# A graph layer with a mixture of experts on one core: TensorE's signals moved from its products to drains

## The chip, the cores and the metric

One Trainium2 chip, of which the kernel uses 1 core. The metric is the device time of one execution in microseconds (us); lower is better. "Before" is the median of 3 runs.

## What is computed

```python
xn = layernorm(x)                                     # 12500 nodes x 256
neighbor = segment_sum(w * xn[src], dst)              # 212500 edges: gather, weigh, add by node
gnn = l2norm(leaky(xn @ W1.T + b1 + (neighbor + neighbor * xn) @ W2.T + b2))
q, k, v = split(xn @ w_qkv + b_qkv)                   # 8 heads of 32, layernorm of k and v
mix = gelu((q @ (k.T @ v / N) + xn) @ w1 + b1) @ w2 + b2 + xn
x = x + gnn + mix
h = layernorm(x)                                      # then 8 experts, the likeliest one for each node,
y = relu(h @ w1[e] + b1[e]) @ w2[e] + b2[e]           # capacity 1.25 * 12500 / 8, hidden width 1024
out = x + y * prob[e]                                 # rows over the capacity get no y
```

All of it is in f32. `src` and `dst` are sorted by `dst`.

## The kernel before

The kernel is written engine by engine, with semaphores set and waited for by hand. A plan made ahead of the build (`side`, `enters`, `e_place`, lines 384 to 523) gives every piece of work a *place*; each engine's program runs through the places in order and does its share of each.

- **Start** (to about 128 us). The rows of `x` are loaded, normalised and stored as `xn`.
- **Pairs.** There are 208 places with a *pair* each: 8 chunks of 128 edges. GpSimd (POOL) issues one indirect DMA for each chunk, which gathers 128 rows of `xn` (`gather_rows`, line 826). The rows of the first 8 pairs come from an earlier, separate gather. The buffer `rows_sb` holds 24 chunks, that is 3 pairs, so the gathers of a pair wait for the products of the pair three before it (`pair_mm`, line 823).
- **Beside the pairs**, TensorE does in places 8 to 49 the ticks of the attention's `k.T @ v` (`kv_step`, lines 928 to 943, 102 ticks, 2 or 3 to a place), in places 50 to 52 the folding of weights (`fold_step`), and from place 53 on the dense products of each of the 98 tiles of 128 nodes (`c_step`, lines 981, 992 to 996, 1005), small products for the routing (`small_products`, lines 1024 to 1046) and, from about 1000 us on, the experts in *units* of two tiles (`unit_tick`: transposes at line 1064, first products at line 1075, second products at line 1094).
- **Tail.** Behind the last pair (place 207, about 2260 us) the rest of the units is done, which is bound to no gather of rows.

Each of TensorE's steps has the same form: some waits (`pe.wait_ge`), then products, of which the last carries `then_inc` on a semaphore. ScalarE, VectorE, POOL and the queues of DMAs wait for these semaphores. TensorE's program has no wait for its own products: it goes on to the next step at once. Where a step's waits are met already, its weight loads and products follow those of the step before without a gap. For instance, the pair's products in short:

```python
m = pe.matmul(psum[0][...], s_sb[...], rows_sb[...], ...)   # eight of them
m.then_inc(pair_mm, 1)                                       # the last one signals
```

Of the kernel before, what the change touches and what calls it, by code (L numbers as in the profile page):

```python
# [33 lines left out]
def build(nc, x, src, dst, weight, dst_grouped, gnn_w1t, gnn_b1, gnn_w2t, gnn_b2,  # L34
# [7 lines left out]
    PAIRS = GROUPS // SIDE  # L42
# [28 lines left out]
    with ctx:  # L71
# [420 lines left out]
        e_place, time, p = [], 0.0, FIRST_C  # L492
# [389 lines left out]
        def tensor_program(pe):  # L882
# [12 lines left out]
            def multiply_pair(p):  # L895
                pe.wait_ge(s_built, p + 1)
                if p < EARLY_PAIRS:
                    pe.wait_ge(early_normed, PC * (p + 1))
                else:
                    for q in (2 * p, 2 * p + 1):  # L900
                        pe.wait_ge(row_ld[q % len(row_ld)], row_value(q))
                if p >= 1:
                    pe.wait_ge(pair_copied, p)
                for j in range(GROUP):
                    for i in range(SIDE):
                        c = (SIDE * p + i) * GROUP + j
                        m = pe.matmul(psum[0][i * COLS:i * COLS + WIN, 0:D], s_sb[:, p % S_SLOTS, i * GROUP + j, :],  # L907
                                      early_row(c) if p < EARLY_PAIRS else rows_sb[:, c % ROW_SLOTS, :],
                                      start=j == 0, stop=j == GROUP - 1, tile_position=(0, i * COLS))
                m.then_inc(pair_mm, 1)  # L910

            def turn_pair(p):
                pe.wait_ge(pair_copied, p + 1)
                if p:
                    pe.wait_ge(grp_added, SIDE * p)
                for h in range(H):
                    m = pe.transpose(psum[7][:, h * P:h * P + SPAN], sums[:, p % SUM_SLOTS, h * P:(h + 1) * P],  # L917
                                     ident[0:SPAN, 0:SPAN])
                m.then_inc(pair_turned, 1)

# [26 lines left out]
            def fold_step(i):  # L947
                if i == 1:
                    pe.wait_ge(fold_kv, 1)
                    pe.wait_ge(wld2, 16 * 11)  # L950
                    for h in range(H):
                        m = pe.matmul(psum[2 + h][:, 0:D + 1], kv_bd[:, h, :], wqt_sb[:, h, :], start=True, stop=True)
                    m.then_inc(fold_q, 1)
                elif i == 2:
                    pe.wait_ge(fold_p, 1)
                    for i in range(H):
                        for h in range(H):
                            pe.matmul(psum[4 + i][:, 0:D], pt_sb[:, h, i * P:(i + 1) * P], w1m_sb[:, h, :],
                                      start=h == 0, stop=h == H - 1)
                    for i in range(H):  # L960
                        for h in range(H):
                            m = pe.matmul(psum[2 + i][:, 0:1], w1m_sb[:, h, i * P:(i + 1) * P], pt_sb[:, h, D:D + 1],
                                          start=h == 0, stop=h == H - 1)
                    m.then_inc(fold_w, 1)

            hidden_tiles, turned_tiles = [0], [0]

            def c_step(t, s):
                r, par = rows(t), t % 2
                if s == 1:  # L970
# [8 lines left out]
                    for f in range(H):  # L979
                        for h in range(H):  # L980
                            m = pe.matmul(psum[2][:, f * P:f * P + r], weff[:, h, f * P:(f + 1) * P],  # L981
                                          c_xnt[:, t % XS, h, 0:r], start=h == 0, stop=h == H - 1)
                    m.then_inc(c_h_mm, 1)
                elif s == 3:
# [10 lines left out]
                    for h in range(H):  # L995
                        m = pe.matmul(gnn, c_s[:, par, h, 0:r], w2g_sb[:, h, :], start=False, stop=h == H - 1)  # L996
                    m.then_inc(c_mm, 1)
                elif s == 7:
                    pe.wait_ge(c_h2, t + 1)
                    if t >= 1:  # L1000
                        pe.wait_ge(c_copied, t)
                    pe.wait_ge(c_gelu, H * hidden_tiles[0])
                    turned_tiles[0] = t + 1
                    for h in range(H):
                        m = pe.transpose(psum[2][:, D + h * P:D + h * P + r], c_out[0:r, t % OS, 0, h * P:(h + 1) * P], ident[0:r, 0:r])
                    m.then_inc(c_turned, 1)

# [3 lines left out]
            def small_products(p):  # L1011
# [7 lines left out]
                for kind, k in steps:  # L1019
# [22 lines left out]
                    else:  # L1042
                        n = tiles_after(k) - tiles_after(k - 1)
                        pe.wait_ge(q_selected, queue_value(k))
                        for i, v in enumerate((tab[:, 0:P], tab[:, P:2 * P], e_wide)):
                            m = pe.matmul(small[:, SLOT_AT + i * n:SLOT_AT + (i + 1) * n], v, sel[:, 0:n],
                                          start=True, stop=True)
                m.then_inc(small_mm, 1)

            def unit_tick(n):  # L1050
                k, j = e_ticks[n]
                bank = psum[x_bank[n]]
                if k < K:
                    if x_before[n] is not None:
# [5 lines left out]
                    if j == 0:  # L1060
                        pe.wait_ge(xs_ld[k % 2], gathered(k))
                        for i in range(size(k)):
                            for h in range(H):
                                m = pe.transpose(bank[:, (i * H + h) * P:(i * H + h + 1) * P],  # L1064
                                                 xs[:, k % 2 * UNIT_TILES + i, h * P:(h + 1) * P], ident[:, :])
                        m.then_inc(x_turned, 1)
                    else:
# [4 lines left out]
                        for i in range(per_tick(k)):  # L1072
                            f = per_tick(k) * (j - 1) + i
                            for h in range(H):
                                m = pe.matmul(bank[:, i * tokens:(i + 1) * tokens], w1_sb[k % 2][:, h, f * P:(f + 1) * P],  # L1075
                                              xt[:, k % 2, h, 0:tokens], start=h == 0, stop=h == H - 1)
                        m.then_inc(l1_mm, 1)

# [12 lines left out]
                for f in range(per_tick(k) * (j - 1), per_tick(k) * j):  # L1091
                    tiles = range(size(k))
                    for i in tiles if f < FC - 1 else reversed(tiles):
                        m = pe.matmul(bank[:, i * D:(i + 1) * D], hid[:, f, i * P:(i + 1) * P], w2_sb[k % 2][:, f, :],  # L1094
                                      start=f == 0 and i == 0, stop=f == FC - 1 and i == 0)
                m.then_inc(l2_mm, 1)

            def side_step(kind, k):
                if kind == "kv":
# [3 lines left out]
                    if m is not None:  # L1103
                        m.then_inc(kv_ticked, 1)
                elif kind == "fold":
# [824 lines left out]
```

## Time and profile before

| | |
|---|---|
| median of 3 runs | 2611.72 us (2609.54 to 2616.43) |
| the profiled execution | 2612.35 us |
| its span, first to last instruction | 2610.1 us |
| TensorE's products (PE) busy | 2044.4 us, 78% of the span |
| TensorE's weight loads (PEld) busy | 1577.3 us, 60% |
| VectorE, ScalarE busy | 1450.1 us (56%), 1001.1 us (38%) |
| POOL busy | 1885.5 us, 72% |
| mean granted clock of TensorE | 0.891 of full speed |

The span is that of the trace; the execution's own time is 2.25 us longer. PE counts the time in which a product is under way by the trace, from its start to a modelled end; products overlap, so consecutive rows begin before the one ahead has ended. PEld is the loading of weights, which overlaps the products. The granted clock has two levels, 1.2 and 2.4 GHz, shown as 0.5 and 1.0.

### The profile page before, as it was taken

To read this page: it belongs to the slowest core of one execution; us is meant where nothing else is said; L and a number is where in the kernel's file an instruction comes from. 1 tells how busy PE (TensorE), PEld (TensorE's weight loads), DVE (VectorE), ACT (ScalarE), POOL (GpSimd) and SP (SyncE) were. 2 spreads that over 40 slices of the span, in tenths; PEclk is the share of its full clock that TensorE was granted. 3 is DMA by queue.
4 is the path that set the end of the run, shared out by engine and by line. 5 is a ranking of instruction groups with operands and counts; after the bars stand their busy time and mean duration, and the time that the engine had idled before them with its cause. 6 is when DMAs were issued, how large, how long until landed. Compare 5 with 4: busy or idle time off the path is not lost. (4 is left out here: it accounts for less than half of the span.)

```text
span 2610.1 us, 40884 instructions
## 1 busy us (share of the span) xinstructions
PE 2044.4 (78%) x12294; PEld 1577.3 (60%) x12294; DVE 1450.1 (56%) x4979; ACT 1001.1 (38%) x2306; POOL 1885.5 (72%) x1891
## 2 busy tenths in 40 slices
PE   0079999965677779989898898867865876977988
PEld 0035655533566557777677776646654665767887
DVE  6765555543577767875556555545544654552223
ACT  4643333311444445444444433323432433422333
POOL 7377777777777777777777777777777777537664
PEclk9979999986888879999999998878877888889999
DMA  9755666544566676777677676566555646659997
GB/s 343 254 161 167 175 171 169 168 131 144 174 182 182 178 245 200 224 225 224 221 233 238 211 234 195 174 209 192 178 184 187 216 147 204 204 146 261 319 353 245
DMA packets 284658, 539.64 MB, mean 207 GB/s; under 512 B 50717, under 2 KB 201229, under 8 KB 266415
## 3 DMA queue, kind: packets, MB, share of 16 engines
q0 software_dynamic: 100032, 242.92, 32.6%
q1 hardware_dynamic: 154017, 255.66, 29.2%
q10 hardware_dynamic: 30390, 38.41, 4.1%
q8 instruction: 103, 1.69, 0.3%
q14 instruction: 116, 0.95, 0.1%
HBM read 466.16 MB, written 73.48 MB: 207 GB/s over the span
## 5 line engine op out<-in xcount | busy, mean ns | idle before, releaser
L826 POOL DMA_INDIRECT rows_sb<-xn_scratch,src_sb x1600 | 1545.5, 966 | 526.7 <-issue 520.1
L907 PE MATMUL bank<-rows_sb,s_sb 128*24 128x256 f32 x3200 | 244.8, 429 | 314.0 <-DMA rows_sb<-xn_scratch,src_sb 303.7
L1075 PE MATMUL bank<-acc 128*128 128x256 f32 (+1 forms) x2112 | 426.0, 356 | 26.1 <-issue 26.1
L1094 PE MATMUL bank<-acc 128*128 128x256 f32 x1680 | 412.0, 390 | 9.9 <-DVE acc L1583 9.9
L1075 PEld LDWEIGHTS bank<-acc 128*128 128x128 f32 x2112 | 355.7, 204 | 62.7 <-issue 27.6
L1817 ACT ACTIVATE acc<-bank,acc 128x256 f32<-128x256 f32 (+1 forms) x528 | 192.1, 428 | 455.9 <-PE bank L1075 455.8
L1094 PEld LDWEIGHTS bank<-acc 128*128 128x128 f32 x1680 | 323.7, 198 | 53.8 <-issue 6.5
L1350 DVE TENSOR_TENSOR acc<-acc,bank 128x48 f32 x832 | 170.7, 205 | 284.9 <-PE bank L917 179.4
L907 PEld LDWEIGHTS bank<-rows_sb,s_sb 128*24 128x24 f32 x3200 | 91.2, 109 | 393.1 <-issue 354.0
L1742 ACT COPY sums<-bank 120x256 f32<-120x256 f32 x208 | 76.5, 368 | 439.5 <-PE bank L907 439.3
L1773 ACT ACT_TABLE_LOAD x95 | 121.9, 1283 | 188.0 <-PE bank L996 187.1
L937 PE MATMUL bank<-arena 128*128 128x512 f32 x392 | 188.2, 603 | 0.0
L841 POOL DMA_INDIRECT acc<-h_scratch,gat_i x105 | 103.1, 982 | 84.4 <-PE bank L1064 39.4
L981 PE MATMUL bank<-arena,weff 128*128 128x128 f32 (+1 forms) x784 | 134.4, 327 | 33.4 <-ACT arena L1797 33.3
L981 PEld LDWEIGHTS bank<-arena,weff 128*128 128x128 f32 x784 | 123.8, 234 | 50.9 <-issue 48.0
L1589 DVE TENSOR_TENSOR acc<-acc 128x512 int32<-128x512 f32 (+1 forms) x66 | 38.6, 585 | 189.7 <-ACT acc L1824 185.2
L1426 DVE TENSOR_TENSOR arena<-bank,bias_sb 128x256 f32<-128x256 f32 x98 | 41.3, 422 | 184.2 <-PE bank L996 183.9
L860 POOL DMA_INDIRECT out_dram<-rows_sb,sca_i x64 | 102.9, 1607 | 38.2 <-issue 19.4
L992 PE MATMUL bank<-w2m_sb,arena 128*128 128x256 f32 x392 | 123.1, 445 | 0.4 <-DVE arena L1431 0.4
L1757 ACT ACTIVATE arena<-bank 128x512 f32<-128x512 f32 x98 | 58.5, 597 | 156.9 <-PE bank L928 154.3
L994 PE MATMUL bank<-w1g_sb,arena 128*128 128x256 f32 x392 | 113.6, 417 | 0.0
L937 PEld LDWEIGHTS bank<-arena 128*128 128x128 f32 x392 | 76.1, 194 | 53.0 <-issue 48.6
(228 smaller groups left out, 3437.2 us busy)
## 6 DMA issues: line engine op xcount, KB each, us to landing
acc<-ffn_first_in SPq DMA_DIRECT2D x66, 1028.0 KB
acc<-ffn_w_in SPq DMA_DIRECT2D x66, 1024.0 KB
rows_sb<-xn_scratch,src_sb POOLq DMA_INDIRECT x1600
arena<-xn_scratch SPq DMA_DIRECT2D x194, 128.0 KB, 3.1
xnt_scratch<-arena SPq DMA_DIRECT2D x97, 128.0 KB, 2.1
arena<-xnt_scratch SPq DMA_DIRECT2D x97, 128.0 KB
arena<-x_in SPq DMA_DIRECT2D x97, 128.0 KB
h_scratch<-arena ACTq DMA_DIRECT2D x97, 128.0 KB
```

What stands on the lines that cost most here:

```text
L826: pool.indirect_dma_start(out=rows_sb[:, c % ROW_SLOTS, :], out_offset=None, in_=xn_d, in_offset=bass.IndirectOffsetOnAxis(ap=src_sb[:, c: ...
L841: pool.indirect_dma_start(out=xs[:, k % 2 * UNIT_TILES + i, :], out_offset=None, in_=h2_d[0:tokens, :], in_offset=bass.IndirectOffsetOnAxi ...
L907: m = pe.matmul(psum[0][i * COLS:i * COLS + WIN, 0:D], s_sb[:, p % S_SLOTS, i * GROUP + j, :], early_row(c) if p < EARLY_PAIRS else rows_s ...
L937: m = pe.matmul(kv[0:r, :], xnt[:, t % R1, h, 0:r], wkv_sb[:, h, :], start=False, stop=h == H - 1)
L981: m = pe.matmul(psum[2][:, f * P:f * P + r], weff[:, h, f * P:(f + 1) * P], c_xnt[:, t % XS, h, 0:r], start=h == 0, stop=h == H - 1)
L992: pe.matmul(mix, c_hid[:, par, f, 0:r], w2m_sb[:, f, :], start=f == 0, stop=f == H - 1)
L994: pe.matmul(gnn, c_xnt[:, t % XS, h, 0:r], w1g_sb[:, h, :], start=h == 0, stop=False)
L1075: m = pe.matmul(bank[:, i * tokens:(i + 1) * tokens], w1_sb[k % 2][:, h, f * P:(f + 1) * P], xt[:, k % 2, h, 0:tokens], start=h == 0, stop ...
L1094: m = pe.matmul(bank[:, i * D:(i + 1) * D], hid[:, f, i * P:(i + 1) * P], w2_sb[k % 2][:, f, :], start=f == 0 and i == 0, stop=f == FC - 1 ...
L1350: dve.tensor_tensor(win, win, turned[:, :, i * COLS:i * COLS + WIN], ALU.add).then_inc(grp_added, 1)
L1773: act.activation(c_hid[:, par, f, 0:r], psum[2][:, f * P:f * P + r], ACT.Gelu, bias=beff[:, f:f + 1]).then_inc(c_gelu, 1)
L1817: act.activation(hid[:, f, 0:tokens], bank[:, i * tokens:(i + 1) * tokens], ACT.Relu, bias=b1_sb[k % 2][:, f:f + 1]).then_inc(l1_relu, 1)
```

## The change

Every `then_inc` of TensorE between the flag at the start and the tail is taken off the last product and put on a `pe.drain()` issued behind it. A drain is an instruction of TensorE's queue without operands; the semaphore is incremented by it. No product, wait, buffer or order is changed, and no other engine's program. The expert units' steps whose place lies behind the last pair (`e_place[n] >= PAIRS`) keep their signal on the product.

The changed program of TensorE has 1,263 such drains: 208 behind the products of a pair, 208 behind a turn, 102 behind the ticks of `kv_step`, 2 in `fold_step`, 98 each at the three signals of `c_step`, 135 behind small products, and in `unit_tick` 35 behind transposes, 140 behind first products and 139 behind second ones. By the place in which they stand, counted in the built program, 185 fall to pairs that start between 128 and 530 us of the profile before, 240 to those between 530 and 1000 us, 423 between 1000 and 1600 us, and 412 from 1600 us on (of which 25 stand behind the products of the last pair).

```diff
--- before.py
+++ after.py
@@ -907,7 +907,7 @@
                         m = pe.matmul(psum[0][i * COLS:i * COLS + WIN, 0:D], s_sb[:, p % S_SLOTS, i * GROUP + j, :],
                                       early_row(c) if p < EARLY_PAIRS else rows_sb[:, c % ROW_SLOTS, :],
                                       start=j == 0, stop=j == GROUP - 1, tile_position=(0, i * COLS))
-                m.then_inc(pair_mm, 1)
+                pe.drain().then_inc(pair_mm, 1)
 
             def turn_pair(p):
                 pe.wait_ge(pair_copied, p + 1)
@@ -916,7 +916,7 @@
                 for h in range(H):
                     m = pe.transpose(psum[7][:, h * P:h * P + SPAN], sums[:, p % SUM_SLOTS, h * P:(h + 1) * P],
                                      ident[0:SPAN, 0:SPAN])
-                m.then_inc(pair_turned, 1)
+                pe.drain().then_inc(pair_turned, 1)
 
             def kv_step(t, s):
                 r, par = rows(t), t % 2
@@ -950,7 +950,7 @@
                     pe.wait_ge(wld2, 16 * 11)
                     for h in range(H):
                         m = pe.matmul(psum[2 + h][:, 0:D + 1], kv_bd[:, h, :], wqt_sb[:, h, :], start=True, stop=True)
-                    m.then_inc(fold_q, 1)
+                    pe.drain().then_inc(fold_q, 1)
                 elif i == 2:
                     pe.wait_ge(fold_p, 1)
                     for i in range(H):
@@ -961,7 +961,7 @@
                         for h in range(H):
                             m = pe.matmul(psum[2 + i][:, 0:1], w1m_sb[:, h, i * P:(i + 1) * P], pt_sb[:, h, D:D + 1],
                                           start=h == 0, stop=h == H - 1)
-                    m.then_inc(fold_w, 1)
+                    pe.drain().then_inc(fold_w, 1)
 
             hidden_tiles, turned_tiles = [0], [0]
 
@@ -980,7 +980,7 @@
                         for h in range(H):
                             m = pe.matmul(psum[2][:, f * P:f * P + r], weff[:, h, f * P:(f + 1) * P],
                                           c_xnt[:, t % XS, h, 0:r], start=h == 0, stop=h == H - 1)
-                    m.then_inc(c_h_mm, 1)
+                    pe.drain().then_inc(c_h_mm, 1)
                 elif s == 3:
                     mix, gnn = psum[3][0:r, 0:D], psum[3][0:r, D:2 * D]
                     pe.wait_ge(c_gelu, H * (t + 1))
@@ -994,7 +994,7 @@
                         pe.matmul(gnn, c_xnt[:, t % XS, h, 0:r], w1g_sb[:, h, :], start=h == 0, stop=False)
                     for h in range(H):
                         m = pe.matmul(gnn, c_s[:, par, h, 0:r], w2g_sb[:, h, :], start=False, stop=h == H - 1)
-                    m.then_inc(c_mm, 1)
+                    pe.drain().then_inc(c_mm, 1)
                 elif s == 7:
                     pe.wait_ge(c_h2, t + 1)
                     if t >= 1:
@@ -1003,7 +1003,7 @@
                     turned_tiles[0] = t + 1
                     for h in range(H):
                         m = pe.transpose(psum[2][:, D + h * P:D + h * P + r], c_out[0:r, t % OS, 0, h * P:(h + 1) * P], ident[0:r, 0:r])
-                    m.then_inc(c_turned, 1)
+                    pe.drain().then_inc(c_turned, 1)
 
 
             small_groups = [0]
@@ -1045,11 +1045,12 @@
                         for i, v in enumerate((tab[:, 0:P], tab[:, P:2 * P], e_wide)):
                             m = pe.matmul(small[:, SLOT_AT + i * n:SLOT_AT + (i + 1) * n], v, sel[:, 0:n],
                                           start=True, stop=True)
-                m.then_inc(small_mm, 1)
+                pe.drain().then_inc(small_mm, 1)
 
             def unit_tick(n):
                 k, j = e_ticks[n]
                 bank = psum[x_bank[n]]
+                behind_gathers = e_place[n] >= PAIRS
                 if k < K:
                     if x_before[n] is not None:
                         k0, j0 = e_ticks[x_before[n]]
@@ -1063,7 +1064,7 @@
                             for h in range(H):
                                 m = pe.transpose(bank[:, (i * H + h) * P:(i * H + h + 1) * P],
                                                  xs[:, k % 2 * UNIT_TILES + i, h * P:(h + 1) * P], ident[:, :])
-                        m.then_inc(x_turned, 1)
+                        (m if behind_gathers else pe.drain()).then_inc(x_turned, 1)
                     else:
                         if j == 1:
                             pe.wait_ge(w1_ld[k % 2], 16 * (k // 2 + 1))
@@ -1074,7 +1075,7 @@
                             for h in range(H):
                                 m = pe.matmul(bank[:, i * tokens:(i + 1) * tokens], w1_sb[k % 2][:, h, f * P:(f + 1) * P],
                                               xt[:, k % 2, h, 0:tokens], start=h == 0, stop=h == H - 1)
-                        m.then_inc(l1_mm, 1)
+                        (m if behind_gathers else pe.drain()).then_inc(l1_mm, 1)
 
                 if n == 0:
                     return
@@ -1093,7 +1094,7 @@
                     for i in tiles if f < FC - 1 else reversed(tiles):
                         m = pe.matmul(bank[:, i * D:(i + 1) * D], hid[:, f, i * P:(i + 1) * P], w2_sb[k % 2][:, f, :],
                                       start=f == 0 and i == 0, stop=f == FC - 1 and i == 0)
-                m.then_inc(l2_mm, 1)
+                (m if behind_gathers else pe.drain()).then_inc(l2_mm, 1)
 
             def side_step(kind, k):
                 if kind == "kv":
@@ -1101,7 +1102,7 @@
                     for t, s in kv_steps(k, (5, 2, 1)):
                         m = kv_step(t, s)
                     if m is not None:
-                        m.then_inc(kv_ticked, 1)
+                        pe.drain().then_inc(kv_ticked, 1)
                 elif kind == "fold":
                     fold_step(k)
                 elif kind == "early":
```

## Rows read from the trace of the kernel before

**Rows 1.** The page: costliest groups (line engine op, xcount | busy, mean ns | idle before)

```profile
L826 POOL DMA_INDIRECT rows_sb<-xn_scratch,src_sb x1600 | 1545.5, 966 | 526.7 <-issue 520.1
L907 PE MATMUL bank<-rows_sb,s_sb 128*24 128x256 f32 x3200 | 244.8, 429 | 314.0 <-DMA rows_sb<-xn_scratch,src_sb 303.7
```

**Rows 2.** Timeline of POOL from 1000 us: start, duration, [idle before]

```profile
1000.21 0.95 POOL L826 DMA_INDIRECT rows_sb<-xn_scratch,src_sb  x1 [0.30 <-issue]
1001.47 0.95 POOL L826 DMA_INDIRECT rows_sb<-xn_scratch,src_sb  x1 [0.30 <-issue]
```

**Rows 3.** Line 826 (POOL's gathers of neighbour rows): why POOL sat idle before them

```profile
L826 POOL DMA_INDIRECT rows_sb<-xn_scratch,src_sb x1600: 949/953/1421, 125.6 to 2249.3; - x178
...
  issue: 520.1, 1590
  PE bank L907: 5.7, 7
```

**Rows 4.** Windows of five stages: length, busy of each engine, granted clock, DMA share, GB/s

```profile
128.00:530.00 402.00, 369.49 (x2176) 221.44 (x2177) 224.01 (x617) 139.63 (x355) 302.48 (x315) 0.95 0.60 169
530.00:1000.00 470.00, 331.07 (x1969) 246.85 (x1968) 288.18 (x1065) 178.18 (x387) 356.87 (x371) 0.80 0.59 177
1000.00:1600.00 600.00, 543.24 (x3295) 444.76 (x3294) 371.28 (x1301) 256.24 (x562) 456.28 (x471) 0.94 0.70 223
1600.00:2260.00 660.00, 499.12 (x3057) 393.56 (x3055) 353.82 (x1275) 235.14 (x505) 502.66 (x517) 0.84 0.60 187
2260.00:2610.00 350.00, 293.94 (x1764) 268.06 (x1763) 123.64 (x369) 116.95 (x350) 195.60 (x135) 0.90 0.85 264
```

**Rows 5.** TensorE's waits in the first four stages, in order: total us, times, longest

```profile
PE bank L907 <- DMA rows_sb<-xn_scratch,src_sb: 7.6, 7, 2.0
...
PE bank L907 <- DMA rows_sb<-xn_scratch,src_sb: 105.2, 36, 7.9
...
PE bank L907 <- DMA rows_sb<-xn_scratch,src_sb: 42.3, 20, 4.7
PE bank L907 <- DVE s_sb L1330: 7.7, 2, 4.2
PE bank L1094 <- DVE acc L1583: 5.7, 2, 3.2
...
PE bank L907 <- DMA rows_sb<-xn_scratch,src_sb: 148.6, 31, 11.0
```

**Rows 6.** Timeline of TensorE's products at 1012 us, full clock, no wait

```profile
1011.28 1.03 PE L994 MATMUL bank<-w1g_sb,arena 128*128 128x256 f32 x4
1012.14 1.03 PE L996 MATMUL bank<-w2g_sb,arena 128*128 128x256 f32 x4
1013.00 0.37 PE L917 MATMUL bank<-ident,sums 120*128 120x120 f32 x2
```

**Rows 7.** The same, its weight loads

```profile
1012.79 0.36 PEld L917 LDWEIGHTS bank<-ident,sums 120*128 120x128 f32 x2
```

**Rows 8.** Timeline at 1013 us: VectorE takes what the last product of line 996 signals

```profile
1013.21 0.42 DVE L1426 TENSOR_TENSOR arena<-bank,bias_sb 128x256 f32<-128x256 f32 x1 [2.30 <-PE bank L996]
```

**Rows 9.** Timeline at 1782 us: VectorE ends, then TensorE starts again, full clock

```profile
1782.41 0.69 DVE L1583 TENSOR_TENSOR acc<-bank,acc 128x512 f32<-128x512 f32 x1
...
1783.21 1.59 PEld L1094 LDWEIGHTS bank<-acc 128*128 128x128 f32 x8 [1.90 <-ACT acc L1817]
1783.24 1.97 PE L1094 MATMUL bank<-acc 128*128 128x256 f32 x8 [1.53 <-DVE acc L1583]
```

**Rows 10.** The eight products of line 1094 without a wait ahead

```profile
1007.79 1.89 PE L1094 MATMUL bank<-acc 128*128 128x256 f32 x8
```

**Rows 11.** Line 1089, a wait of TensorE's sequencer: duration ns min/median/max

```profile
L1089 PEldq EVENT_SEMAPHORE  x64: 51/51/2001, 1041.4 to 2592.5; - x64
```

**Rows 12.** Windows of the first four stages, line 907 alone: busy and count of products and loads

```profile
128.00:530.00 402.00, 53.35 (x720) 19.29 (x720) 0.95 0.60 169
530.00:1000.00 470.00, 60.10 (x720) 22.61 (x720) 0.80 0.59 177
1000.00:1600.00 600.00, 61.42 (x864) 23.43 (x864) 0.94 0.70 223
1600.00:2260.00 660.00, 80.53 (x992) 29.24 (x992) 0.84 0.60 187
```

**Rows 13.** Timeline at 736 us: a gather, and the pair that waits for its landing

```profile
735.42 0.95 POOL L826 DMA_INDIRECT rows_sb<-xn_scratch,src_sb  x1 [0.31 <-issue]
...
738.55 1.06 PE L907 MATMUL bank<-rows_sb,s_sb 128*24 128x256 f32 x16 [1.08 <-DMA rows_sb<-xn_scratch,src_sb]
```

**Rows 14.** Timeline of TensorE at 734 us: four products at the lower clock

```profile
734.31 1.92 PE L994 MATMUL bank<-w1g_sb,arena 128*128 128x256 f32 x4
```

## The prediction

> **What bounds the kernel now.** I read the costliest groups first, then who waits for whom, then both by stage. POOL issues 1600 gathers of neighbour rows, 966 ns each, and TensorE's products of the pairs sit idle 303.7 us because such rows have not landed [rows 1]. The gathers follow each other at 1.26 us, 0.95 of work and a fixed 0.30 of issue [rows 2]. Of their idle time 520.1 us are that issue, and only 5.7 us, in 7 places, are waits for TensorE [rows 3]. So from 128 to 2260 us POOL sets the pace, and TensorE follows at the distance of one landing. Behind 2260 us comes a tail that needs TensorE's units and their weights.
>
> The reader should see that TensorE follows closely. It is busy 369 of 402 us from 128 to 530, and 543 of 600 us from 1000 to 1600; only from 530 to 1000 and from 1600 to 2260 has it much room [rows 4]. Its waits for rows in the four stages are 7.6, 105.2, 42.3 and 148.6 us [rows 5]. That is the room in which a slower TensorE can hide, and it is not spread evenly. A change that costs TensorE time everywhere is therefore paid in the first and the third stage.
>
> **What a drain costs.** Nothing is removed but the increment on a product, which cost nothing that I can see: the signalling product of line 996 and the turn behind it overlap like any other two. The group of line 996 ends at 1012.14 + 1.03 = 1013.17, and the turn's first product starts at 1013.00, 0.17 us earlier [rows 6]; its weights were asked for at 1012.79, 0.38 us ahead of that end [rows 7]. VectorE takes the signal at 1013.21, 0.04 behind the end [rows 8], so there is no late signal for a drain to bring forward either.
>
> What is added is a point at which TensorE must be empty before its queue goes on. The trace of before has no such point on TensorE. The nearest is one where it waits for another engine: VectorE ends at 1782.41 + 0.69 = 1783.10, the weights load at 1783.21, the product starts at 1783.24, so 0.14 us from an end to a start [rows 9]. And the eight products then take 1.97 us where the same eight without a wait ahead take 1.89 [rows 10], 0.08 more. A drain with work right behind it so costs the lost overlap, the restart and the slow first product: 0.17 + 0.14 + 0.08 = **0.39 us**. I take this value, since rows 9 hold the same sequence of end, signal, load and product. Bounds: below, nothing, if the drain does not hold the queue. Above, a step often opens with several waits that are met already; in front of a busy engine they were read in its shadow, behind a drain they are not. Such a wait takes the sequencer at least 51 ns [rows 11], and three of them make 0.15: 0.54 us.
>
> **The sum by stage.** The stages hold 185, 240, 423 and 412 drains, of the last 25 behind the last pair. How far may TensorE fall behind before POOL stops? A pair's first gather needs the products of the pair three before. From 530 to 2260 us there are 720/16 + 864/16 + 992/16 = 161 pairs [rows 12], 10.7 us a place, 32 us for three. Off that go the pair's own gathers, 8 x 1.26 = 10 us, and about 4 us from the last gather to the end of the products: that gather is issued at 735.42, its pair starts at 738.55 and takes 1.06 [rows 13]. About 18 us remain. What TensorE loses beyond its waits and these 18 us stops POOL and is never made good, since POOL has no slack.
>
> - 128 to 530: 185 x 0.39 = 72, less 7.6 of waits, less 18: POOL stops for **46 us**.
> - 530 to 1000: 240 x 0.39 = 94, and the 18 carried over, against 105 of waits and a clock that recovers (next paragraph): **0**, and TensorE is level again.
> - 1000 to 1600: 423 x 0.39 = 165, less 42 of waits for rows, 13 of waits for VectorE (7.7 + 5.7 [rows 5]), 25 by the clock, 18 of distance: **67 us**.
> - 1600 to 2260: 387 x 0.39 = 151, and 18 carried over, against 149 of waits and 27 by the clock: **0**.
> - The 25 drains behind the last pair: 10 us, of which I count a third, **3 us**, since few of the tail's steps there are short of TensorE.
>
> The clock gives something back. Four products take 1.92 us at the lower level [rows 14] and 1.03 at the full one [rows 6]. A mean of 0.94 from 1000 to 1600 is 12% of the stage, 72 us, at 1.2 GHz, and 0.84 from 1600 to 2260 is 32%, 211 us [rows 4]. These spells go with waits for rows, and where TensorE is late it does not wait. At the full level it would save half of what it works in them: at most 36 us in the third stage, of which I take 25; in the fourth I take it as busy in a quarter of the low time, 27 us.
>
> The sum is 46 + 67 + 3 = **116 us**. The other engines' work is unchanged and they wait longer; the tail begins later and keeps its length. Against the profiled execution's own 2612.35 us this gives **2728 us**; the median of the runs shown, 2611.72, is 0.63 us lower, which changes nothing here. About 0.3%, 8 us, is what a measurement of this kernel can tell from no change.
>
> With 0.27 us a drain the same sum gives 24 + 0 + 16 + 0 + 2 = 42, so 2654 us; with 0.54 it gives 74 + 0 + 130 + 51 + 5 = 260, so 2872 us. That is this case's own range.
>
> **The rivals.**
>
> *Not slower: the bubble hides.* POOL is the bound, and 304 us of waits are there to fall into. The point that decides is where the loss fits into waits and distance: (7.6 + 18) / 185 = 0.14 us a drain in the first stage, (42 + 13 + 25 + 18) / 423 = 0.23 in the third. A drain that only takes its 51 ns in the sequencer, while loads behind it still go ahead by 0.38 us, stays below both: 2612 us, and at 0.2 us 37 - 26 = 11 us more, 2623. Against it: a signal that tells of the last product's end can't be sent before that end, and a queue in order stands until it is sent. The change would then also not do what it says, if the signal went out earlier. The Trainium skill has both sides: "PSUM — Partial Sum Buffer", section "Engine vs sequencer instructions", says that a drain waits until the engine is fully idle, and that the increment belongs on the product; "Perfetto Trace Analysis", section "Per-engine timelines", lists a drain with what the sequencer does alone. By the first rule the forecast holds, by the second this rival; no run here shows which. Chance 0.13.
>
> *Slower still: the clock falls.* A gap every microsecond or so may keep TensorE at the lower level for longer, not shorter. From 128 to 530 us, busy nearly throughout, it has 0.95; from 530 to 1000, busy 331 of 470 us, 0.80 [rows 4]. If 1000 to 2260 us falls from about 0.89 to 0.75, some 28% more of its 1042 us of work there runs at half speed, 146 us, and the 52 us given back are lost: some 2900 us. Against it: gaps of 0.4 us are short beside the waits of up to 11 us [rows 5]. Chance 0.08.
>
> *Faster.* Of the pace-setter's time only those 5.7 us are owed to TensorE: 2607 us at best, which is no measurable gain. More would have to come from something that no row shows. Chance 0.05.
>
> **How the numbers follow.** The forecast case, 2654 to 2872 us, has 0.74, and with the fall of the clock slower gets 0.82; the hidden bubble gets 0.13 as "same"; faster 0.05. The range from 2612 to 2860 leaves out the faster cases, half of the hidden ones, and most of the clock's fall: about 0.2.
>
> **What would show it.** Right: the turn behind line 996 starts about 0.2 us after its end instead of 0.17 before; TensorE's waits for rows shrink to little from 1000 to 1600 us; POOL's gathers get waits for line 907 of some 110 us in all, first between 300 and 530 us; the last gather starts near 2360 instead of 2249.3 us; the clock from 1000 to 1600 is above 0.94. Wrong: gaps behind drains under 0.15 us or a last gather at 2250 (the first rival); a clock under 0.85 from 1000 to 1600 (the second); POOL without waits though the time has grown.

## The result and the profile after

The changed kernel takes 2744.63 us, the median of 8 runs (2738.95 to 2748.17), against 2612.21 us for the kernel before in the same comparison. The ratio is 1.0501, with a 95% interval of [1.0489, 1.0513]: 132 us slower, where 2728 us was forecast. The profiled execution has a span of 2739.1 us, 129.0 more than before, and a mean granted clock of 0.929 instead of 0.891.

The source view of the line of the gathers, after (its columns are those of [rows 3]):

```profile
L826 POOL DMA_INDIRECT rows_sb<-xn_scratch,src_sb x1600: 947/953/1516, 126.0 to 2361.3; - x178
...
  issue: 507.3, 1548
  PEq L910: 102.1, 51
...
  PE bank L907: 64.2, 22
```

POOL's own work is what it was: a gather still takes 953 ns in the median. What is new is the line in the middle. Line 910 is the drain behind a pair's products (from line 1049 on, a line of before has a number one higher now), and 51 gathers waited for it, 102.1 us in all; before, seven gathers waited 5.7 us for TensorE [rows 3]. The last gather starts at 2361.3 us instead of 2249.3, so 112 of the 129 us have come to pass by the time POOL is done with them. The last line is read from the other side: TensorE now waits 64.2 us for rows to land, where it waited 303.7 [rows 1]. Almost four fifths of its slack have been filled.

The windows of the same five stages, moved to where their pairs now lie (columns as in [rows 4]):

```profile
128.00:580.00 452.00, 398.62 (x2289) 231.10 (x2290) 235.45 (x646) 146.92 (x374) 329.56 (x345) 0.99 0.57 162
580.00:1040.00 460.00, 339.54 (x1953) 238.06 (x1951) 288.82 (x1075) 177.23 (x384) 349.82 (x362) 0.84 0.59 177
1040.00:1710.00 670.00, 578.49 (x3196) 409.49 (x3191) 361.12 (x1263) 250.31 (x548) 443.98 (x458) 0.98 0.62 196
1710.00:2390.00 680.00, 563.60 (x3078) 386.27 (x3076) 357.19 (x1283) 239.25 (x510) 499.94 (x514) 0.90 0.58 184
2390.00:2739.00 349.00, 294.69 (x1749) 266.05 (x1748) 121.80 (x361) 113.71 (x343) 192.17 (x132) 0.91 0.83 258
```

The third stage has grown from 600 to about 670 us, and the granted clock is higher in each of the first four stages than in [rows 4] (0.98 against 0.94 in the third). TensorE's waits for rows by the same stages, of which the first and the third have none left among their largest, are these two lines in the second and the fourth:

```profile
PE bank L907 <- DMA rows_sb<-xn_scratch,src_sb: 39.5, 12, 7.2
...
PE bank L907 <- DMA rows_sb<-xn_scratch,src_sb: 24.7, 10, 3.1
```

And one drain from near, in the timeline at 1050 us, the counterpart of [rows 6 to 8]:

```profile
1050.02 1.03 PE L996 MATMUL bank<-w2g_sb,arena 128*128 128x256 f32 x4
1051.10 0.42 DVE L1427 TENSOR_TENSOR arena<-bank,bias_sb 128x256 f32<-128x256 f32 x1 [4.46 <-PEq L997]
...
1051.25 0.20 PEld L917 LDWEIGHTS bank<-ident,sums 120*128 120x128 f32 x2 [0.61 <-issue]
1051.28 0.40 PE L917 MATMUL bank<-ident,sums 120*128 120x120 f32 x2 [0.23 <-issue]
```

The products of line 996 end at 1050.02 + 1.03 = 1051.05. VectorE starts 0.05 us later, as before (0.04), so the signal comes no earlier and hardly later. The weights of the turn load only at 1051.25, 0.20 behind that end, where they loaded 0.38 ahead of it; its products start 0.23 behind the end instead of 0.17 ahead. So VectorE is served as before, and what has changed is when TensorE's queue goes on.

**What each drain took.** Every product of one trace has its counterpart in the other, so the step from a signalling product to the second product of the next step can be compared at the full clock, pair of lines by pair of lines (medians). It grew by 0.344 us from line 1075 to 1094, where no wait instruction stands between; by 0.415 to 0.420 from lines 928, 996 and 1094 to the turn; by 0.41 from the turn to a pair's products; by 0.57 from line 981 to 992; and by only 0.165 from a pair's products to line 941.

**Where TensorE and POOL fell behind.** The starts of the pairs' first products, and of their gathers, in both traces give the lateness in us (pairs counted from 0, like the places):

| at pair | TensorE | its gathers |
|---|---|---|
| 48 (end of the first stage) | 29.2 | 11.8 |
| 91 (end of the second) | 19.2 | 15.6 |
| 120 | 75.3 | 54.6 |
| 145 (end of the third) | 110.4 | 93.5 |
| 152 | 111.2 | 107.5 |
| 207 (last) | 125.2 | 111.9 |

The span adds the last 4 us. TensorE's column is a reading at single pairs, which swings where TensorE waits in one of the traces and not in the other: in the fourth stage it is 124.2 us at pair 156 and 110.5 at pair 160. The gathers' column does not swing so.

### The profile page after: what moved, and what is told of

It is laid out like the page before. It is cut to its first block and busy times, and to the rows that moved or that the text cites. A ratio compares the mean times of both kernels' runs of the same rounds, so it can differ in the third digit from the quotient of the medians.

```text
span 2739.1 us, 42147 instructions
## 1 busy us (share of the span) xinstructions
PE 2183.1 (80%) x12294; PEld 1533.7 (56%) x12294; DVE 1453.3 (53%) x4979; ACT 1002.1 (37%) x2306; POOL 1887.2 (69%) x1891
## 5 line engine op out<-in xcount | busy, mean ns | idle before, releaser
L1095 PE MATMUL bank<-acc 128*128 128x256 f32 x1680 | 424.4, 397 | 20.5 <-issue 8.1
L1076 PEld LDWEIGHTS bank<-acc 128*128 128x128 f32 x2112 | 341.3, 200 | 113.8 <-issue 85.8
L1095 PEld LDWEIGHTS bank<-acc 128*128 128x128 f32 x1680 | 313.1, 196 | 108.2 <-issue 69.9
L907 PE MATMUL bank<-rows_sb,s_sb 128*24 128x256 f32 x3200 | 234.9, 414 | 124.8 <-DMA rows_sb<-xn_scratch,src_sb 64.2
L992 PE MATMUL bank<-w2m_sb,arena 128*128 128x256 f32 x392 | 134.5, 476 | 32.4 <-issue 31.3
L981 PE MATMUL bank<-arena,weff 128*128 128x128 f32 (+1 forms) x784 | 124.2, 307 | 39.0 <-ACT arena L1798 24.2
L981 PEld LDWEIGHTS bank<-arena,weff 128*128 128x128 f32 x784 | 106.9, 212 | 71.7 <-issue 71.5
L917 PE MATMUL bank<-ident,sums 120*128 120x120 f32 x416 | 86.3, 291 | 64.8 <-issue 47.3
L917 PEld LDWEIGHTS bank<-ident,sums 120*128 120x128 f32 x416 | 43.3, 145 | 134.4 <-issue 129.8
```

What stands on the lines that cost most here:

```text
L992: pe.matmul(mix, c_hid[:, par, f, 0:r], w2m_sb[:, f, :], start=f == 0, stop=f == H - 1)
```

## The experiments

All variants send every signal through one function, `tell(m, s, tail)`, where `m` is the step's last product, `s` the semaphore, and `tail` marks the expert units behind the last pair. The changed kernel is `(m if tail else pe.drain()).then_inc(s, 1)`. Its lines move the numbers below it up by 3 to 8, so line 907 is 910 to 915 in what follows. Each variant is compared with the kernel before on the same chip; that stood at 2613.2 to 2615.2 us.

### Is it the signal or the queue?

```diff
-(m if tail else pe.drain()).then_inc(s, 1)
+m.then_inc(s, 1)
+if not tail:
+    pe.drain()
```

> Every signal is back on the last product, and the drain stays behind it without a signal. Theory (the drain holds TensorE's queue until it is empty, and that is the whole cost): about 2745 us, as the changed kernel, within 8 us. Rival (the loss comes from signals that reach the other engines later): about 2612 us, as the kernel before.

It took 2746.85 us, ratio 1.0497 [1.0467, 1.0526]. The source view of the gathers of this variant:

```profile
L826 POOL DMA_INDIRECT rows_sb<-xn_scratch,src_sb x1600: 948/954/1515, 125.9 to 2369.3; - x178
...
  PE bank L912: 106.5, 49
```

The gathers now wait for the products themselves, since these signal again, and they wait as long (106.5 us). So the loss has nothing to do with when the signal leaves. It is the empty queue behind the drain.

### One stage at a time

```diff
+at = [0]                                    # the place, set as the program is written
 def tell(m, s, tail=False):
-    (m if tail else pe.drain()).then_inc(s, 1)
+    drained = not tail and at[0] < 50                                     # first stage: 201 drains
+    drained = not tail and 92 <= at[0] < 146                              # third stage: 423
+    drained = not tail and (50 <= at[0] < 92 or at[0] >= 146)             # second and fourth: 639
+    drained = not tail and (50 <= at[0] < 92 or 146 <= at[0] < 190)       # the same without the last 18 pairs: 508
+    (pe.drain() if drained else m).then_inc(s, 1)
```

Each variant has one of the four lines. The first stage:

> Drains in places 0 to 49 only (201 of them), signals on the products elsewhere. Theory, by the trace after: POOL stood for 16 us there, which nothing makes good: about 2628 us (2622 to 2635). The sum of the prediction has 46 us for this stage: 2658. Rival (each drain costs its share of the 132 us): 132 x 201 / 1263 = 21 us, 2633.

It took 2626.87 us, ratio 1.0045 [1.0028, 1.0062]. TensorE is 29.4 us late at pair 48, as in the changed kernel, and POOL stops for less than half of the 46 us that the prediction had there:

```profile
L826 POOL DMA_INDIRECT rows_sb<-xn_scratch,src_sb x1600: 949/954/1454, 126.3 to 2267.7; - x178
...
  PEq L899: 21.3, 14
```

The last gather is 18.4 us late, of which 15.4 have come by pair 64, before TensorE's waits of the second stage catch it up. (This profiled execution took 2633.78 us, 7 above the median of the variant, so its lateness is at the high end.) The stage costs about what it cost inside the whole.

The third stage:

> Drains in places 92 to 145 only (423), where TensorE has little room. Theory: 423 x 0.36 = 152 us of TensorE, less some 42 + 13 of its waits, 25 by the clock and 18 of distance, so 54 us, up to the 78 us that POOL stood there in the trace after: 2666 to 2690. Rival (each drain costs its share): 132 x 423 / 1263 = 44 us, 2656.

It took 2704.29 us, ratio 1.0347 [1.0325, 1.0369], more than I had expected.

```profile
L826 POOL DMA_INDIRECT rows_sb<-xn_scratch,src_sb x1600: 948/954/1522, 125.9 to 2338.8; - x178
...
  PEq L899: 68.5, 27
  PE bank L913: 7.2, 10
```

At pair 145, where the drains end, TensorE is 96.2 us late and its gathers 79.3. Seven pairs later the gathers are 89.7 us late, although not a drain stands between. The 17 us of distance between the two were no gift but a loan: TensorE made up 6 us of its lateness in these pairs (96.2 to 90.0), and POOL paid the other 10.

The second and the fourth stage, where the prediction counts nothing, and the same without the last 18 pairs:

> Drains in places 50 to 91 and from 146 on only (639), where TensorE waited 105 and 149 us for rows. Theory: nearly all hidden, 0 to 20 us, 2612 to 2632. Rival (each drain costs its share): 132 x 639 / 1263 = 67 us, 2679.

> Drains in places 50 to 91 and 146 to 189 only, so that the last 18 pairs have none. Drains up to the end (the run on the places with room) cost 22 us, of which POOL stood only some 9. Theory (TensorE came 12 us late out of the last pairs, and the tail pays that in full; without drains there it is level again by then): 2612 to 2622 us. Rival (the loss lies in the drains of the earlier places): 2630 or more.

With the last pairs it took 2636.92 us, ratio 1.0088 [1.0071, 1.0105], just above what I had expected; without them 2617.49 us, ratio 1.0011 [0.9999, 1.0023], no difference that the interval can tell from none. 508 drains, each of which holds the queue, cost 6 us at most by that interval, where TensorE has waits to fall into. The gathers of the two:

```profile
L826 POOL DMA_INDIRECT rows_sb<-xn_scratch,src_sb x1600: 949/954/1476, 125.7 to 2258.8; - x178
```

```profile
L826 POOL DMA_INDIRECT rows_sb<-xn_scratch,src_sb x1600: 949/953/1460, 125.8 to 2257.8; - x178
```

In the first POOL's last gather is only 9.5 us late, but TensorE is 22.6 us late at the last pair, and the span grows by 24.0. In the other TensorE is 8.5 us late there, the gathers 8.4, and the span of the profiled execution grows by 7.0. What TensorE is behind at the last pair is paid in the tail, whether POOL has waited for it or not.

The three parts cost 11.7, 89.1 and 21.7 us, 122 together, the whole 132. The stages are nearly independent of each other.

### The tail

```diff
-(m if tail else pe.drain()).then_inc(s, 1)
+pe.drain().then_inc(s, 1)                   # 172 more, in the tail
```

> The changed kernel with drains behind the units of the tail too (172 more). Theory (TensorE sets the tail's pace, and a drain costs it 0.35 to 0.4 us): 60 to 68 us, less up to 30 us that it waits there: 2775 to 2813 us. Rival (the loads of the experts' weights set the tail's pace): 2745 to 2755.

It took 2786.95 us, ratio 1.0659 [1.0637, 1.0682]: 42 us above the changed kernel, 0.25 us for each of the 172 drains. (Of the 43.8 us by which the profiled spans differ, 7 stand already at the last pair, before any of these drains; without them it is 0.21 us.) TensorE sets the tail's pace, so that a third of a price, as the prediction took it for the drains behind the last pair, was too little.

### Where did the first stage's loss go?

I compared the starts of the same products in both traces for the first stage. The steps behind drains, with the slow product that follows some of them, grew by 45 us, and one step shrank by 17: that from line 943 to 935, inside a tick of the attention. In the timeline of the kernel before:

```profile
250.41 0.39 PE L943 MATMUL bank<-arena,ones 128*128 128x128 f32 x2
250.44 0.37 ACT L1751 COPY arena<-bank 128x256 f32<-128x256 f32 x1
...
250.87 0.19 PEld L935 LDWEIGHTS bank<-bkv_hl,ones_r 128*128 128x128 f32 x1 [0.26 <-issue]
250.90 0.47 PE L935 MATMUL bank<-bkv_hl,ones_r 128*128 128x512 f32 x1
...
255.22 0.39 PE L943 MATMUL bank<-arena,ones 128*128 128x128 f32 x2
255.36 0.48 PE L935 MATMUL bank<-bkv_hl,ones_r 128*128 128x512 f32 x1
```

and of the changed kernel:

```profile
254.87 0.39 PE L943 MATMUL bank<-arena,ones 128*128 128x128 f32 x2
255.01 0.48 PE L935 MATMUL bank<-bkv_hl,ones_r 128*128 128x512 f32 x1
...
257.05 0.38 PE L928 MATMUL bank<-ident,arena 128*128 128x128 f32 x2
257.51 0.48 PE L941 MATMUL bank<-arena 128*128 128x129 f32 x2
```

In the kernel before the step takes 0.49 us where a tick follows another directly, and 0.14 where a pair lies between. Line 935 waits there for ScalarE's copy of the transposes that ended the tick before (`kv_copied`), by the program and by the times: the copy ends at 250.44 + 0.37 = 250.81, the weights load at 250.87. The view puts that down as 0.26 us of issue, on the weight loads. The source view of line 935 has such idle time in one line each, of the kernel before

```profile
  issue: 17.5, 59
```

and of the changed kernel

```profile
  issue: 3.5, 5
```

In the changed kernel the step takes 0.14 us here: the drain behind line 928 has held line 941 for longer than the copy was late. I took that for 0.32 us in each of some 100 ticks, and tested it with the drains of the ticks alone and with all others of these places.

```diff
+    drained = not tail and at[0] < 50 and s is kv_ticked        # the ticks alone: 102 drains
+    drained = not tail and at[0] < 50 and s is not kv_ticked    # all others: 99
```

> Drains only behind the some 100 key-value ticks of the places below 50, the rest as in the kernel before. By the theory of the hidden wait, each such tick of the kernel before already stands 0.32 us between its outer products and the next tile's bias product for ScalarE's copy, so 100 drains of 0.34 us are nearly all swallowed: TensorE 0 to 5 us late at pair 48, the last gather at most 3 us later, 2612 to 2617 us. By the rival, a plain share of what all drains of these places did (28 us of lateness at pair 48 and 18 us at the last gather), ticks alone give half: 14 us of lateness, the gather 7 to 9 us later, 2620 us.

> The other half: drains behind every signal of the places below 50 but those of the key-value ticks, some 100 drains of 0.4 us, 40 us in all. By the theory of the hidden wait the same 31 us in the ticks and the 8 us of visible waits swallow most of these too: 0 to 8 us of lateness at pair 48, the last gather at most 4 us later, 2612 to 2618 us, so that the two halves add up to far less than the whole. By the rival of plain shares 14 us of lateness, the gather 9 us later, 2621 us.

The ticks alone took 2613.23 us, ratio 1.0000 [0.9989, 1.0010], all others 2614.40 us, ratio 1.0005 [0.9996, 1.0015]: neither can be told from the kernel before. TensorE is 6.9 and 11.3 us late at pair 48, the last gather 2.8 and 4.9 us; a little above what I had expected. By the gathers and the times both lie well below the rival's halves (14 us of lateness, gathers 7 to 9 us late), by TensorE's lateness the first clearly and the second not by much.

```profile
L826 POOL DMA_INDIRECT rows_sb<-xn_scratch,src_sb x1600: 949/953/1517, 126.0 to 2252.1; - x178
```

```profile
L826 POOL DMA_INDIRECT rows_sb<-xn_scratch,src_sb x1600: 947/953/1464, 126.1 to 2254.3; - x178
```

(The first is that of the ticks alone.) But my reason holds only in part. In the second variant the step from line 943 to 935 still takes what it took before, 0.378 us from start to start in the median, so the hidden wait takes in the ticks' own drains and no others, and only those where a tick follows a tick: 53 of them in the compared stretch, 17 us and not 31. The rest of that variant's drains went into waits for rows and into cheaper steps: the 36 from a pair to line 941 cost 0.17 us each, and the 44 from a turn to a pair 8.2 us in all where 0.41 each would be 18, since TensorE waited there before. With the ticks alone these same 44 steps, without drains of their own, shrink by 8.5 us in all: TensorE, late by the ticks, falls into the same waits. So each half has these waits to itself, and the whole has them once. What does not fit into the waits is 7 and 11 us with the halves and 29 us with both.

### What a met wait costs behind a drain

The prediction's upper bound came from waits that are already met. Four more of them, on constants long reached, were put behind each signal of the kernel before, behind each drain of the changed one, and ahead of each drain. They make two instructions a signal (4060 wait instructions on TensorE's queue in place of 1534).

```diff
     (m if tail else pe.drain()).then_inc(s, 1)    # ahead of this line, or behind it:
+    if not tail:
+        pe.wait_ge(consts, 8)
+        pe.wait_ge(gmin_made, 3)
+        pe.wait_ge(flag_cols, 1)
+        pe.wait_ge(flag_done, 1)
```

> The kernel before, with two more wait instructions of TensorE's sequencer (four semaphores that have long been met) behind each of the 1263 signalling products; no drain. Theory (a wait that is met costs nothing while the engine still works through its queue): 2604 to 2620 us, as the kernel before. Rival (each costs its 51 ns or so of TensorE wherever it stands): 2 x 51 ns x 1263 = 129 us of TensorE, of which some 20 to 40 us come through.

> The changed kernel with the same two wait instructions behind each drain. Theory (behind an empty queue nothing hides them, about 0.075 us each by the steps with more waits in the trace after): 0.15 us more for each drain, 423 x 0.15 = 63 us in the third stage, 185 x 0.15 = 28 in the first, 387 x 0.15 = 58 less some 25 of waits that are left in the fourth: 2840 to 2870 us. Rival (a drain has one price, whatever stands behind it): 2745 us.

> The changed kernel with the same four met waits as in the run that had them behind each drain, now ahead of each drain, between the last product and it. By the theory that a met wait costs 0.1 us only where TensorE's sequencer works with an empty queue behind it, these pass while the last products still run: 2740 to 2760 us, the steps' transitions as in the changed kernel, clock 0.92 to 0.93. By the rival that a wait instruction next to a drain costs its 0.1 us wherever it stands, the time of the other run comes back, 3080 to 3120 us.

| the waits stand | time, us | ratio |
|---|---|---|
| in the kernel before, no drains | 2613.32 | 1.0003 [0.9994, 1.0013] |
| in the changed kernel, ahead of the drains | 2742.83 | 1.0487 [1.0462, 1.0512] |
| in the changed kernel, behind the drains | 3107.83 | 1.1877 [1.1853, 1.1901] |

The same 2526 instructions are free in the first two, where the steps behind them take what they took without them (medians differ by 0 to 5 ns), and cost 363 us in the third, three to four times the 95 to 125 that I had expected of it. The timeline of the third shows the step of above:

```profile
1170.00 1.03 PE L1004 MATMUL bank<-w2g_sb,arena 128*128 128x256 f32 x4
1171.08 0.42 DVE L1435 TENSOR_TENSOR arena<-bank,bias_sb 128x256 f32<-128x256 f32 x1 [7.34 <-PEq L896]
1171.44 0.20 PEld L925 LDWEIGHTS bank<-ident,sums 120*128 120x128 f32 x2 [0.82 <-issue]
1171.47 0.40 PE L925 MATMUL bank<-ident,sums 120*128 120x120 f32 x2 [0.45 <-issue]
```

The turn starts 0.44 us behind the end at 1171.03, 0.21 more than in the changed kernel, and nearly every step behind a drain has grown by 0.21 to 0.23. The source view of one of the waits' lines says 51 ns for each:

```profile
L901 PEldq EVENT_SEMAPHORE  x704: 51/51/51, 126.8 to 2844.3; - x176
```

But they don't follow each other at 51 ns. Single records of the step from a turn to a pair's products, ns behind the end of the drain:

```
                       waits start at          weights load   first product
changed kernel         101, 207                283            314
with two waits more    101, 207, 313, 419      495            526
```

One takes 106 ns of the queue, and two of them the 212 ns that the steps grew by. For 1263 drains that is 268 of the 363 us. The other 95 us go with the clock. In four windows of this run, the first four stages (columns as in [rows 4]):

```profile
128.00:700.00 572.00, 443.86 (x2550) 258.24 (x2551) 266.30 (x766) 154.58 (x393) 387.55 (x406) 0.96 0.51 145
700.00:1260.00 560.00, 421.20 (x2090) 299.22 (x2090) 316.13 (x1166) 208.69 (x447) 348.52 (x361) 0.78 0.52 157
1260.00:2060.00 800.00, 613.59 (x3192) 431.05 (x3191) 353.50 (x1232) 243.55 (x529) 455.36 (x471) 0.93 0.53 165
2060.00:2760.00 700.00, 534.03 (x2687) 367.39 (x2687) 311.48 (x1113) 210.16 (x448) 427.56 (x441) 0.83 0.50 155
```

the granted clock is 0.96, 0.78, 0.93 and 0.83, where the changed kernel had 0.99, 0.84, 0.98 and 0.90; over the span it is 0.886 against 0.929, and TensorE's products are busy 2310.7 us instead of 2183.1. What this costs can be read inside the steps, from the distances between successive products of one line with no signal between. From the changed kernel to this run they grew by 91 us in all; the 6977 of them that lie at the full level in both traces grew by 0.1 us together, and the 523 that fell from the full level to the lower one by 90.8. So nearly the whole remainder is TensorE's time at the lower level. Why the clock was granted less was not tested.

## Why the prediction came near, and where its terms were off

The time lies 17 us above the forecast (the profiled execution 13), but the terms miss by more than their sum does: one is 30 us too high, three are together 43 too low. That the sum came so near is in good part luck.

- **POOL is the bound, and TensorE's lateness stops it.** Right: 102.1 us of gathers behind the drain of a pair, the first of them in the first stage, the last gather at 2361.3 us where about 2360 was named.
- **What a drain costs, 0.39 us.** Right in size: 0.34 to 0.42 us for most steps, 0.17 and 0.57 at the ends. The parts are split otherwise. From line 996 to the turn the lost overlap is 0.17 and the restart 0.23 instead of 0.14, since two waits stand there, and the slow first product adds 0.02. From line 1075 to 1094, with no wait instruction, the first product starts 0.244 us later: 0.17 of overlap and 0.07 of restart, and the slow first product adds 0.10. The bound for met waits, 51 ns each from [rows 11], was a duration and not a spacing: 106 ns. The upper bound of 2872 us has a second slip: at 0.54 us the second stage's 240 drains and the 18 carried over make 148 us against 105 of waits, and the sum counts nothing for what is left.
- **First stage, 46 us: failed, 13.8 by pair 56, 15.6 with the second stage.** "185 x 0.39 = 72, less 7.6 of waits, less 18": TensorE lost 29 and not 64 us beyond its waits, and the distance of 18 was near what the trace has (17.4 at pair 48). The price does not hold for all kinds of steps there (0.17 behind a pair), the visible waits in front of the pairs' products took in some 10 us instead of 7.6, and the wait for ScalarE's copy, which the profile lists as issue and which I had not counted, another 17.
- **Second stage, 0.** Right: POOL lost nothing more between pairs 56 and 91 but 2 us (13.8 to 15.6), and the drains of this stage and most of the fourth alone can't be measured.
- **Third stage, 67 us: too low, 78, and 14 more behind it.** TensorE lost 91 us (19.2 to 110.4), where the prediction's own terms give 165 - 42 - 13 - 25 = 85; 13 of the 91 went into the distance, in which TensorE already stood by 3.6 us when the stage began (pair 91) and by 16.9 when it ended. The step that failed is the 18 of distance with "0" for the fourth stage: that lets TensorE work off the 18 us in its waits there. In the first seven pairs of the fourth stage POOL's lateness went from 93.5 to 107.5 us instead, as it went on rising without any drain in the run of the third stage alone. At the end of the first stage the same distance was worked off, since there waits of 105 us [rows 5] follow at once.
- **Fourth stage, 0: 4** from pair 152 to the last (107.5 to 111.9), as good as right for what its own drains do to POOL.
- **Tail, 3 us: failed, 17.** TensorE enters it 13 us later than POOL's gathers and pays all of them, since TensorE sets the pace there (0.21 to 0.25 us for each drain added), and the 25 drains behind the last pair come on top.
- **The clock gives something back.** Right in sign: 0.98 in the third stage instead of 0.94, 0.90 in the fourth instead of 0.84. In size it was too high: the distances between successive products of one line, with no signal between, are 13.6 us shorter in sum in the third stage than before and 1.8 in the fourth, where the prediction took 25 and 27. (The first two products behind each signal, where the clock can't be told from the drain, are left out of this reading.)

Of the rivals, *the bubble hides* had the queue go on behind the drain. The timeline shows a hold of 0.40 us a time, whose place and not its presence decides: 508 drains cost nothing measurable and 423 others 89 us. By the Trainium skill, "PSUM — Partial Sum Buffer", section "Engine vs sequencer instructions", a drain waits until the engine is fully idle, and the increment belongs on the product. The trace agrees: the drain of line 910 lasts 1.03 us in the median, about the length of the products that it waits for (1.06 us in [rows 13]), and the run with the signal on the product and a bare drain behind lost as much. By the Trainium skill, "Perfetto Trace Analysis", section "Per-engine timelines", the drain is one of the instructions that the sequencer does alone. The trace agrees in that all 208 rows of line 910 stand on the lane of TensorE's queue (PEldq), and there each holds what is queued behind:

```profile
L910 PEldq DRAIN  x208: 869/1033/1907, 122.3 to 2383.3; - x104
```

What the rival needs beside that, loads that go ahead of the drain's end, is not there: the turn's weights load 0.20 us behind the products' end.

*The clock falls* did not happen to this change; with two waits more behind each drain it was granted less in all four stages, most in the second and fourth. *Faster* had nothing to gain from: VectorE started 0.05 us behind the product's end with the drain and 0.04 without.

## What to carry to other kernels

Leave the increment on the last product: it already tells of that product's end, and a drain in its place holds TensorE's queue for about 0.4 us while the next step's weights could load. Price such a hold stage by stage, against the waits of that stage, those among them that the profile lists as issue (comparing the starts of like steps finds them); a distance between engines delays the bill but does not pay it, unless waits follow soon. Whatever must stand next to a drain, waits above all, goes ahead of it and not behind.

## What the runs showed of the hardware

- A met wait instruction on TensorE's queue is free while products are under way ahead of it (2526 of them: ratio 1.0003, the steps' medians unchanged) and takes 106 ns behind a drain, although its record lasts 51.
- With 0.4 us holds between its steps, and shorter waits for rows in their place, TensorE was granted a higher clock (0.929 instead of 0.891 over the span); with 0.2 us more a hold, a lower one (0.886). At an unchanged level the distances between successive products of one line did not change (0.1 us over 6977 of them).
- A wait for another engine can stand in the profile as issue of the weight loads: 17.5 us before line 935, of which the drains took 14.
